# New step lists, identity transposes and row factors in a one-core attention and routed-spline kernel

## The edit

Each group gets a list of steps of its own, as does each batch. Five turned copies of sixteen are on VectorE instead of three. Identity transposes whose output nobody reads are put on TensorE: more at the start, 12 before the first projection, some before each late fill, and around the turn of the extremes. The extremes' split in three bfloat16 parts takes the upper halves of the float32 numbers in place. The wait for the row scales stands later, the second factors stand ahead of most row writes, and the rows of pair 1 are made by VectorE, those of pair 5 alone by GpSimd. ScalarE signals each half of the signs. The diff, cut:

```diff
-ROWS_BY_POOL = (3, 6)
-WARM_UP = 20
+ROWS_BY_POOL = (5,)
+ROWS_BY_DVE = (1,)
+WARM_UP = 30
+WARM_BETWEEN = 12
+WARM_LATE = {"o": 8, "yt": 4, "key": 6, "oht": 5, "ga": 2}
+WARM_LAST = (14, 8)
+WARM_FROM = NU + 8
...
-PREP = {"xt0": -16, "xt1": -16, "q0": -13, "k0": -11, "q1": -9, "k1": -5, "va": -3, "vb": -1}
-SECOND_PREP = {"xt0": -12, "xt1": -12, "q0": -11, "k0": -9, "q1": -7, "k1": -5, "va": -3, "vb": -1}
-FIRST_PREP = {"xt0": -12, "xt1": -11, "q0": -10, "k0": -9, "q1": -8, "k1": 0, "va": 1, "vb": 3}
-X_STEPS = [(-16, -15, -13), (-15, -14, -13), (-20, -19, -17), (-20, -19, -17)]
...
-POST = {"feats": 2, "feats_low": 3, "o": 4, "stats": 6, "residual": 8, "x1_stats": 9, "yn": 11, "yt": 14, "key": 16,
-        "oht": 18, "ga": 20, "picked": 19, "later": 21, "extremes": 21}
-LATE_POST = {"feats": 1, "feats_low": 2, "o": 3, "stats": 4, "residual": 6, "x1_stats": 7, "yn": 8, "yt": 9, "key": 11,
-             "oht": 12, "ga": 13, "picked": 13, "later": 14, "extremes": 14}
-LAST_POST = {"feats": 1, "feats_low": 1, "o": 2, "stats": 3, "residual": 4, "x1_stats": 5, "yn": 6, "yt": 7, "key": 8,
-             "oht": 9, "ga": 10, "picked": 10, "later": 11, "extremes": 11}
+POSTS = [
...
+    {"feats": 0, "feats_low": 1, "o": 2, "stats": 3, "residual": 6, "x1_stats": 7, "yn": 10, "yt": 12, "key": 14,
+     "oht": 16, "ga": 17, "picked": 17, "later": 17, "extremes": 20},
+    {"feats": 0, "feats_low": 0, "o": 2, "stats": 3, "residual": 5, "x1_stats": 6, "yn": 7, "yt": 8, "key": 11,
+     "oht": 12, "ga": 16, "picked": 14, "later": 17, "extremes": 18},
+    {"feats": 0, "feats_low": 0, "o": 2, "stats": 3, "residual": 5, "x1_stats": 5, "yn": 7, "yt": 7, "key": 8,
+     "oht": 9, "ga": 13, "picked": 12, "later": 12, "extremes": 17},
+    {"feats": 0, "feats_low": 1, "o": 2, "stats": 3, "residual": 4, "x1_stats": 6, "yn": 7, "yt": 10, "key": 11,
+     "oht": 14, "ga": 16, "picked": 15, "later": 15, "extremes": 17},
+]
+PREPS = [
+    {"xt0": -12, "xt1": -11, "q0": -10, "k0": -9, "q1": -8, "k1": 0, "va": 1, "vb": 3},
+    {"xt0": -12, "xt1": -12, "q0": -11, "k0": -9, "q1": -9, "k1": -7, "va": -3, "vb": -1},
+    {"xt0": -16, "xt1": -15, "q0": -14, "k0": -11, "q1": -9, "k1": -5, "va": -3, "vb": -1},
+    {"xt0": -16, "xt1": -16, "q0": -14, "k0": -11, "q1": -9, "k1": -5, "va": -6, "vb": -1},
+]
...
-    at = base_slot(j) + (POST if j < N_GROUPS - 5 else LATE_POST if j < N_GROUPS - 4 else LAST_POST)[name]
+    at = base_slot(j) + POSTS[j][name]
...
-    return g % 16 in (3, 7, 11)
+    return g % 16 in (1, 2, 7, 9, 11)
...
                 for c in range(KC):
-                    ins = act.activation(signT[:, c, 0:size * P], ps[:, c * GT * P:c * GT * P + size * P],
-                                         ACT.Sign, bias=gbT[:, 1, c:c + 1], scale=gbT[:, 0, c:c + 1])
-                ins.then_inc(sign_ready, 1)
+                    act.activation(signT[:, c, 0:size * P], ps[:, c * GT * P:c * GT * P + size * P],
+                                         ACT.Sign, bias=gbT[:, 1, c:c + 1],
+                                         scale=gbT[:, 0, c:c + 1]).then_inc(sign_ready, 1)
...
-            chain(dve.tensor_reduce(tmm[:], psT[0][0:NTILE, 0:2 * P].rearrange("p (e n) -> p e n", e=2),
+            chain(dve.tensor_reduce(tmm[:, 0, :], psT[0][0:NTILE, 0:2 * P].rearrange("p (e n) -> p e n", e=2),
                                     AX.X, ALU.min))
-            chain(dve.tensor_copy(tmm_b[:, 0, :], tmm[:]))
-            chain(dve.tensor_tensor(tmm_rest[:], tmm[:], tmm_b[:, 0, :], ALU.subtract))
-            chain(dve.tensor_copy(tmm_b[:, 1, :], tmm_rest[:]))
-            dve.tensor_tensor(tmm_b[:, 2, :], tmm_rest[:], tmm_b[:, 1, :], ALU.subtract).then_inc(tmm_ready, 1)
-
-            dve.wait_ge(scales_ready, N_GROUPS - N_LATE + 1)
+            chain(dve.tensor_tensor(tmm[:, 1, :], tmm[:, 0, :], tmm_b[:, 0:2], ALU.subtract))
+            dve.tensor_tensor(tmm[:, 2, :], tmm[:, 1, :], tmm_b[:, 2:4], ALU.subtract).then_inc(tmm_ready, 1)
+
             dve.wait_ge(lohi_filled, 1)
...
+            dve.wait_ge(scales_ready, N_GROUPS - N_LATE + 1)
             sum_at = chain.mark(dve.scalar_tensor_tensor(out=sq[:], in0=xs1[:], scalar=2.0, in1=delta[:],
...
+            def make_rows(i):
+                dve.wait_ge(c_ready, 1)
+                for n in (2 * i, 2 * i + 1):
+                    ins = dve.tensor_scalar(rows_b[:, n, :], x1[:, n, :], c1[:, n:n + 1], c0[:, n:n + 1],
+                                            ALU.mult, ALU.add)
+                made[i] = chain.mark(ins)
+
+            factors(0)
+            for i in ROWS_BY_DVE:
+                make_rows(i)
+            write_chosen(0)
+            factors(1)
+            for i in range(1, NT // 2):
+                write_chosen(i)
...
                     for c in range(KC):
+                        pe.wait_ge(sign_ready, KC * j + c + 1)
                         ins = pe.matmul(keys, signT[:, c, i * P:(i + 1) * P], route[:, c, :],
...
+            def keep_warm(count):
+                for _ in range(count):
+                    pe.transpose(psT[0][:, 0:P], ident, ident)
+
+            keep_warm(WARM_UP)
             for s in SLOTS:
...
                 for name, i in fills_at(s):
+                    if s >= WARM_FROM:
+                        keep_warm(WARM_LATE[name])
+                    elif (name, i) == ("q0", 0):
+                        keep_warm(WARM_BETWEEN)
                     fills[name](i)
 
+            keep_warm(WARM_LAST[0])
             pe.wait_ge(acc_ready, 1)
             for e in range(2):
                 ins = pe.transpose(psT[0][0:NTILE, e * P:(e + 1) * P], acc[:, e, :], ident)
             ins.then_inc(accT_ready, 1)
+            for _ in range(WARM_LAST[1]):
+                pe.transpose(psV[:, 0:P], ident, ident)
             pe.wait_ge(tmm_ready, 1)
```

More of the change, by code:

```diff
@@ L46 @@
 NP = 5
-PREP = {"xt0": -16, "xt1": -16, "q0": -13, "k0": -11, "q1": -9, "k1": -5, "va": -3, "vb": -1}
-SECOND_PREP = {"xt0": -12, "xt1": -12, "q0": -11, "k0": -9, "q1": -7, "k1": -5, "va": -3, "vb": -1}
-FIRST_PREP = {"xt0": -12, "xt1": -11, "q0": -10, "k0": -9, "q1": -8, "k1": 0, "va": 1, "vb": 3}
-PREPS = [FIRST_PREP, SECOND_PREP, PREP, PREP]
-X_STEPS = [(-16, -15, -13), (-15, -14, -13), (-20, -19, -17), (-20, -19, -17)]
-START = {"low_q": -12, "low_k": -12, "low_v": -8, "low_o": 4, "biases": -12, "table": 0, "route_signs": 0,
-         "slope_signs": 1, "route": 1, "high_o": 3}
@@ new lines @@
+POSTS = [
+    {"feats": 2, "feats_low": 3, "o": 5, "stats": 6, "residual": 8, "x1_stats": 10, "yn": 11, "yt": 15, "key": 17,
+     "oht": 18, "ga": 20, "picked": 19, "later": 20, "extremes": 21},
+    {"feats": 0, "feats_low": 2, "o": 4, "stats": 6, "residual": 7, "x1_stats": 8, "yn": 9, "yt": 14, "key": 15,
+     "oht": 18, "ga": 20, "picked": 18, "later": 23, "extremes": 21},
+    {"feats": 1, "feats_low": 3, "o": 4, "stats": 6, "residual": 8, "x1_stats": 10, "yn": 13, "yt": 15, "key": 16,
+     "oht": 17, "ga": 20, "picked": 18, "later": 22, "extremes": 22},
+    {"feats": 0, "feats_low": 2, "o": 3, "stats": 5, "residual": 6, "x1_stats": 9, "yn": 11, "yt": 14, "key": 16,
+     "oht": 17, "ga": 19, "picked": 18, "later": 21, "extremes": 20},
+    {"feats": 1, "feats_low": 2, "o": 3, "stats": 4, "residual": 6, "x1_stats": 7, "yn": 8, "yt": 9, "key": 11,
+     "oht": 12, "ga": 13, "picked": 13, "later": 15, "extremes": 18},
+    {"feats": 0, "feats_low": 1, "o": 2, "stats": 3, "residual": 6, "x1_stats": 7, "yn": 10, "yt": 12, "key": 14,
[7 more added lines that the diff above has]
+]
@@ L70, in base_slot @@
+PREPS = [
[4 rows of a table added]
+]
+X_STEPS = [
+    [-17, -15, -13],
+    [-15, -14, -13],
+    [-21, -19, -18],
+    [-22, -22, -18],
+]
+RECIP = 2
+START = {"low_q": -13, "low_k": -13, "low_v": -9, "low_o": 6, "biases": -13, "table": 0, "route_signs": -1,
+         "slope_signs": -1, "route": 1, "high_o": 3}
 def base_slot(j):
@@ L213, in sandwich @@
         phalf = sb("phalf", [P, NT])
-        tmm = sb("tmm", [NTILE, 2])
-        tmm_rest = sb("tmm_rest", [NTILE, 2])
-        tmm_b = sb("tmm_b", [NTILE, 3, 2], BF16)
+        tmm = sb("tmm", [NTILE, 3, 2])
+        tmm_b = tmm[:].rearrange("q k e -> q (k e)").bitcast(BF16).rearrange("q (s w) -> q s w", w=2)[:, :, 1]
         lohi = sb("lohi", [P, NT, 2])
@@ L285, in copied_out @@
                     "va": (v_ready, 2 * i + 1), "vb": (v_ready, 2 * i + 2),
-                    "o": (o_copied, i + 1), "yt": (sign_ready, i + 1),
+                    "o": (o_copied, i + 1), "yt": (sign_ready, KC * (i + 1)),
                     "key": (onehot_ready, i + 1), "oht": (onehotT_ready, i + 1), "ga": (gathered, i + 1)}[name]
@@ L375, in yn_scale @@
                     pool.tensor_tensor(r12[:, r], vt[2][:, r], mhalf[:, r], ALU.pow).then_inc(x1_scale, 1)
-                    chain(pool.tensor_scalar(nm1[:, r], mv1[:, r, 0], -1.0, None, ALU.mult))
             def later_scales(n, size, last_group):
                 r = slice(n, n + size)
```

(36 more changed lines are left out.)

## The program it belongs to

```python
# block 1: attention; the 256 features are 4 heads of 64
x = x + layernorm(attn(layernorm(x)))
scores = q @ k.T / 2                    # per batch and head, 512 x 512
feats  = softmax(scores) @ v
attn   = feats @ Wo + bo
# block 2: each token picks one of 64 tiles (4 features each) by signs
xf     = layernorm(x) * gamma + beta
tile   = argmax over the best cluster of sign(xf) @ tile_sigs.T
x_sl   = the 4 features of the tile;  mn, mx = extremes of x_sl over ALL tokens of that tile
u      = clip((x_sl - mn) / (mx - mn + 1e-8), 0, 1 - 1e-6); gi = int(16 * u)
delta  = (base[tile, j, gi] + slope[tile, j, gi] * (16 * u - gi)) * oscale[tile]
x      = x + layernorm(layernorm(x) with delta added at the 4 features)
```

## Where the time went without the edit

| | |
|---|---|
| median of 3 executions | 241.24 us (238.8 to 244.58) |
| profiled execution, its own time | 240.0 us |
| its span | 238.2 us |
| TensorE matmul busy | 178.4 us (75%) |
| VectorE busy | 169.3 us (71%) |
| ScalarE busy | 128.5 us (54%) |
| GpSimd busy | 74.6 us (31%) |
| row maximum on VectorE, 128 x 512, x64 | 683 ns each |
| copy of turned probabilities on ScalarE, 128 x 512, x52 | 588 ns each |

### Profiler output for the unedited kernel

The page is one execution under the profiler, slowest core; times in us unless marked ns, Lnnn a source line. Parts: engine busy times, 40 slices in busy tenths (PEclk is TensorE's granted clock), DMA queues, the critical chain, the costliest instruction groups (busy, mean ns, idle before and its releaser), DMA issues. The chain is left out here.

```text
span 238.2 us, 4434 instructions
## 1 busy us (share of the span) xinstructions
PE 178.4 (75%) x1494; PEld 138.0 (58%) x1494; DVE 169.3 (71%) x464; ACT 128.5 (54%) x299; POOL 74.6 (31%) x186
## 2 busy tenths in 40 slices
PE   3699699999899999799999997987878546230000
PEld 3567477688777888586777885765657424110000
DVE  2628865588667679957779699559957637757755
ACT  2524466756576774848487567865474442200072
POOL 0220200020022016162426146604771234371343
PEclk9979989999999999999999999998899995555555
DMA  5842000000000000000000000000000000000035
GB/s 166 226 135 86 1 0 0 4 0 3 0 0 3 0 3 1 1 4 0 0 3 3 0 3 3 0 3 0 0 3 0 0 0 4 1 1 0 0 132 220
DMA packets 5174, 6.00 MB, mean 25 GB/s; under 512 B 2080, under 2 KB 3488, under 8 KB 5152
## 3 DMA queue, kind: packets, MB, share of 16 engines
q1 hardware_dynamic: 4464, 5.56, 7.2%
q10 hardware_dynamic: 688, 0.17, 0.3%
HBM read 3.63 MB, written 2.10 MB: 24 GB/s over the span
## 5 line engine op out<-in xcount | busy, mean ns | idle before, releaser
L533 ACT ACTIVATE probs<-psS,nmax 128x512 f32<-128x512 f32 x64 | 44.4, 693 | 47.4 <-DVE nmax L661 47.4
L661 DVE TENSOR_REDUCE nmax<-psS 128x1 f32<-128x512 f32 x64 | 43.6, 683 | 21.7 <-PE psS L1053 21.5
L1086 PE MATMUL psV<-probsT,V 128*64 128x128 f32 x512 | 35.7, 282 | 5.2 <-ACT probsT L540 2.2
L1086 PEld LDWEIGHTS psV<-probsT,V 128*64 128x64 f32 x512 | 28.0, 138 | 16.6 <-issue 9.1
L1071 PE MATMUL psT<-cst,probs 128*128 128x128 f32 x256 | 36.9, 282 | 0.0
L540 ACT COPY probsT<-psT 128x512 f32<-128x512 f32 x52 | 30.6, 588 | 11.0 <-PE psT L1071 9.9
L1071 PEld LDWEIGHTS psT<-cst,probs 128*128 128x128 f32 x256 | 29.1, 144 | 3.6 <-issue 3.5
L416 POOL COPY rwide<-rrec 128x256 f32<-128x256 f32 x16 | 7.4, 462 | 63.3 <-DVE rrec L672 63.3
L1053 PE MATMUL psS<-k_lo,q_hi 64*128 64x512 f32 x64 | 16.1, 496 | 0.5 <-DVE k_lo L646 0.5
L406 POOL TENSOR_TENSOR pick<-yn,onehot 128x256 f32<-128x256 f32 x16 | 10.5, 670 | 18.1 <-DVE onehot L744 14.8
L591 ACT ACTIVATE rows_b<-x,c 128x256 f32<-128x256 f32 x12 | 6.1, 588 | 16.5 <-DVE c L920 16.5
(11 more groups left out here) (167 smaller groups left out, 430.6 us busy)
## 6 DMA issues: line engine op xcount, KB each, us to landing
out_dram<-rows_b SPq DMA_DIRECT2D x8, 256.0 KB, 2.1
x_in<-in_L_attn_x SPq DMA_DIRECT2D x3, 512.0 KB, 3.5
x_in<-in_L_attn_x SPq DMA_DIRECT2D x2, 256.0 KB, 3.5
wq<-in_L_attn_Wq SPq DMA_DIRECT2D x1, 256.0 KB, 5.2
wk<-in_L_attn_Wk SPq DMA_DIRECT2D x1, 256.0 KB, 6.0
wv<-in_L_attn_Wv SPq DMA_DIRECT2D x1, 256.0 KB, 6.2
wo<-in_L_attn_Wo SPq DMA_DIRECT2D x1, 256.0 KB, 5.4
cst<-in_shape_constants ACTq DMA_DIRECT2D x1, 160.0 KB, 3.2
```

Of the source, the lines that this page charges most:

```text
L533: act.activation(probs[:, g % NP, :], psS[g % NS][:], ACT.Exp, bias=nmax[:, g % 8:g % 8 + 1], scale=1.0, accum_out=rsum[:, n % 4, h:h + 1] ...
L661: dve.tensor_reduce(nmax[:, g % 8:g % 8 + 1], psS[g % NS][:], AX.X, ALU.max, negate=True).then_inc(max_ready, 1)
L1086: ins = pe.matmul(psV[DH * i:DH * i + DH, m * P:(m + 1) * P], V[:, b % 2, k, cols], probsT[:, (g + i) % NP, k * P:(k + 1) * P], start=(k = ...
```

## Timing with the edit

Run time went down by 5.6%.

The kernel after took 227.06 us (median of 4 executions, 225.01 to 228.36) against 241.24 us before (238.8 to 244.58): a ratio of 0.9436, with a 95% interval of 0.9324 to 0.9548. That is 14.2 us less by the medians. The profiled execution took 226.88 us, its span is 225.0 us.

The account below looks back on a forecast made before the run. It took TensorE to set the pace up to about 160 us and the tail to be engines waiting in turn. Its terms, 1 + 1 + 4 + 1 + 1.5 + 1.5 = 10 us, led from 241.2 to 231.2 us, between 226.5 and 236.5.

Parts of the forecast that it names:

- From 40 to 190 us it counted 1 us: Main stretch, 40 to 190 us: TensorE sets the pace up to about 160 us, so a different order wins only 1 us.
- The tail's 4 us: Last tile, features to output: its feature parts and output projection ahead of the key choice shrink 6.8 to about 3 us.
- fills the last tile's waits: Tail: work of tiles 12 to 14 was to run while the last tile waits; no size of its own.
- The clock's 1 us in the tail: Tail: identity transposes keep the clock up where it was 0.50, making real matmuls on the path about 1 us shorter.
- The start's 1 us: Start: 12 transposes before the first projection hold the clock high, which was 0.74 between 12 and 18 us; 1 us won.
- Behind the extremes, 1.5 us forecast: Sum over the extremes: an earlier start, no longer held for the row scales, wins 1.1 us, two dropped casts 0.4 us.
- The row factors and rows, 1.5 us forecast: End: second factors ahead of the writes and two rows fewer on GpSimd leave a chain of VectorE writes; 1.5 us won.
- The 5.4 us of work: Between 40 and 190 us: eight more turned copies, 0.68 us each, bring 5.4 us to VectorE, which has little room.

## Afterwards

### Why the prediction held, and where it missed

The main cause of the 14.2 us is the order of the steps of the last four groups (tiles 10 to 15). With the new lists alone the kernel before went from 243.34 to 230.83 us (11.0 us by the means that the ratio compares); with the old list put back for these four groups alone the new kernel took 239.35 us, beside 226.9 and 227.2 us for two variants that kept the new lists (one without the late identity transposes, one with three turned copies on VectorE), on one chip. The prediction forecast 231.2 us (226.5 to 236.5), with the new order of the last tile's steps as its largest term. The measured 227.06 us lies near the lower end; 10 us were forecast and 14.2 us came, and several terms were far off.

- **From 40 to 190 us it counted 1 us, and this is the step that failed.** It read the pace of the whole stretch from the window of 80 to 100 us, where TensorE is busy 19.02 of 20 us. That holds up to 160 us (0.8 us won there), not for the last seven score units: they took 21.2 us before and 15.4 us after. The windows of the kernel before showed it: between 170 and 180 us TensorE was busy 6.85 and VectorE 5.66 of 10 us. Signs, key, one-hot and gather of tiles 10 and 11 stood among the last score units: the last pair of scores waited in TensorE's order behind a key that waited 1.74 us for signs, and the last row maximum waited on VectorE behind a feature part that waited 1.28 us for ScalarE. TensorE was also at a granted clock of 0.66 between 165 and 170 us (1.00 in the new kernel). With that one group's old list put back into the new kernel, the last exponential came at 180.4 instead of 174.6 us and the kernel took 233.09 us. Which of the group's steps costs most was not tried: there the key did not wait, but a row maximum stood behind the residual, and the clock fell to 0.50 for 5 us.
- **The tail's 4 us, from the last tile's features to its attention output: 2.8 us.** It shrank from 6.8 to 4.1 us, for the reason given: the feature parts and the output projection now stand ahead of the key choice of tiles 12 and 13. With the old lists for tiles 12 to 15 put back it was 6.9 us again, and the kernel took 233.97 us. Another 3.5 us came just ahead of it, from the last exponential to the features (12.5 before, 9.0 us after), which the sum did not have; with the same old lists back it was 11.7 us.
- **That the deferred work "fills the last tile's waits" was too kind.** From the last tile's attention output to the end of the extremes the new kernel takes 14.8 us and the old one 11.5 us. The extremes of tiles 10 and 11 (190.57 to 192.66 us on VectorE) and the key of tile 14 now stand between the last tile's residual and its statistics, which start 5.7 us after the attention output instead of 3.7 us. This gives 3.3 us back.
- **The clock's 1 us in the tail: nothing measured.** The mechanism on the clock is real (0.83 and 0.91 of full speed in the two windows of 190 to 210 us, 0.50 without the transposes), but without them the kernel took 226.86 us, the same within the intervals, which are too wide to tell 1 us. The matmuls on that path are few and short, and the identity transposes stand in TensorE's order ahead of them: 1.21 us from rows to transposes for the last tile with them, 0.56 us without.
- **The start's 1 us: won, and lost again to the new start order, which the sum did not have.** The clock between 12 and 18 us rose from 0.74 to 1.00, and from the first projection to the first scores it took 4.9 instead of 6.2 us. But the first projection started at 13.00 us instead of 11.66 us: the new lists let VectorE make the low parts of two weights ahead of the normalized x, which starts at 9.28 us instead of 7.92 us. So the first scores came at 17.86 and 17.89 us, the first exponential 0.4 us later. With the lists alone, without the added transposes, the first exponential came at 22.06 us, and in the five variants that had both at 20.4 to 20.6 us. The order of the start was not tried alone.
- **Behind the extremes, 1.5 us forecast: 1.7 us.** From the last extreme to the sum over them it went from 3.7 to 2.0 us, by the later wait and the two casts less.
- **The row factors and rows, 1.5 us forecast: 2.0 us.** From the last norm's power on GpSimd to the end of the last write it went from 11.4 to 9.4 us; the last seven writes now run without a gap, 4.74 us. Both of these are read from the traces and were not tried one by one; the kernel with the lists alone lacks them (3.2 and 11.4 us there). These 3.2 us and the 1.6 us of the start, less 0.8 us by which that kernel is quicker from the last tile's attention output to the extremes, come near the 3.8 us between its 230.83 us and 227.06 us, measured in separate sets of runs.
- **Five copies instead of three on VectorE: no loss or gain that can be told.** The 5.4 us of work that it adds to VectorE did not show; with three the kernel took 227.16 us.

The range held in part by luck: terms that were too small (the last score units, the stretch before the features) and terms that did not come (clock, start) or were given back (3.3 us) partly cancelled: 6.7 us up to the last exponential, 3.5 to the features, 2.8 to the output, 3.3 back, 1.7 and 2.0 behind, 13.4 us.

The Trainium skill, page "TensorE: Matmul & The Clock Gate", Part 1, says that the slow state is the default and that activity releases it. The traces agree, with 0.50 where TensorE was busy 4.66 and 1.22 of 10 us, and 0.83 and 0.91 in the same windows filled with identity transposes. The same page of the Trainium skill advises, in its table "Why this matters for your kernels", keeping TensorE free of idle gaps to avoid drops of throughput. Here that advice, followed with identity transposes in the tail, kept the clock and gained nothing that could be measured, 227.06 against 226.86 us in separate sets of runs.

### What to carry to other kernels

When engines work through fixed orders, look at the seam where the main loop runs out: here it paid to put pipelined work of earlier tiles that waits on a chain of other engines behind the last unit of the loop, and the last tile's first steps ahead of it. Read such a stretch from its own windows and from the spacing of one operation of the loop (here 2.5 us a unit over the first 56, then 3.0 us before and 2.2 us after), never from the middle of the kernel. Fillers that hold the clock must be weighed against the wait that they add to each real matmul behind them.

### What the runs showed of the hardware

TensorE's slow clock followed a stall inside the loop, not only the idle tail: with the steps of tiles 10 and 11 put back among the last score units TensorE was busy 3.05 of 5 us, and in the next 5 us the granted clock was 0.50 although it was busy 4.32 us; in the new kernel it was 1.00. The kernel before shows the same a little milder, between 165 and 170 us, after 3.73 busy us of 5, and so does the new kernel with the old list for tiles 10 to 15, with 0.66 between 170 and 175 us after 3.71 busy us of 5. But a stall was not always followed by it: in the kernel before, the 5 us with 2.88 busy us and the next 5 us both had 1.00.

```profile
160.00:165.00 5.00, 3.73 (x38) 2.44 (x34) 4.86 (x14) 3.40 (x9) 2.14 (x4) 1.00 0.00 0
165.00:170.00 5.00, 5.00 (x38) 3.59 (x36) 4.79 (x16) 1.79 (x5) 3.12 (x9) 0.66 0.00 0
170.00:175.00 5.00, 2.88 (x32) 2.39 (x30) 3.66 (x12) 3.49 (x9) 4.11 (x17) 1.00 0.00 0
175.00:180.00 5.00, 3.96 (x38) 2.72 (x38) 2.00 (x7) 3.87 (x10) 3.54 (x11) 1.00 0.02 3
```

A wrong order can so be paid twice, by the wait and by half speed behind it: the 16 matmuls of one pair of weighted sums took 1.97 us at 0.50 and 1.09 us at 1.00. And half speed over the whole tail, from 190 us on, cost nothing that could be measured, since VectorE sets the pace there (busy 9.34 of 10 us between 190 and 200 us, 8.11 in the next 10 us).
